# Count-matrix build of a graph kernel: seven visits per packed word, sender one-hots made on Pool

## What was changed

The packed word now holds seven visits (three bits each), and above them the group of its last visit, so one register load per word replaces three per ten visits. TensorE waits once per word until that group's bank has been zeroed. The 128 column one-hot is issued by GpSimd, with a semaphore of its own on which TensorE waits at each visit besides the one of VectorE. ScalarE zeroes a pair of banks right behind its copy, where it did so one pair later.

```diff
-AV = 2 * VB
-AB = NVA // AV
+AV = 7
+AB = -(-NVA // AV)
+ROOM_BIT = 3 * AV
...
@@ gpsimd
+            pool.wait_ge(s("keys_copied"), GA)
+            pool.wait_ge(s("fill_turned"), N_FILL)
+            for v in range(NVA):
+                if v >= HOTS:
+                    pool.wait_ge(s("visit_built"), v - HOTS + 1)
+                pool.tensor_scalar(src_hot(v), iota_h[:, NSRC:NSRC + P], KS[:, 1, v:v + 1], None, ALU.is_equal).then_inc(s("src_hot"), 1)
@@ scalar
-                if 1 <= j <= (SUBS - BANKS) // 2:
-                    act.wait_ge(s("pair_copied"), j)
-                    act.copy(banks(j - 1), zeros2).then_inc(s("banks_zeroed"), 2)
+                if j < (SUBS - BANKS) // 2:
+                    act.wait_ge(s("pair_copied"), j + 1)
+                    act.copy(banks(j), zeros2).then_inc(s("banks_zeroed"), 2)
@@ vector
-            dve.tensor_scalar(room_words, view(HB, 1200 + VB - 1, [[VB, 2 * AB]], 1).bitcast(I32), 1.0, None, ALU.add)
+            done(dve.tensor_scalar(bank_words, view(HB, 1200 + AV - 1, [[AV, AB]], 1).bitcast(I32), ROOM_BIT, None, ALU.logical_shift_left))
...
             for v in range(NVA):
                 if v >= HOTS:
                     dve.wait_ge(s("visit_built"), v - HOTS + 1)
-                dve.tensor_scalar(src_hot(v), iota_h[:, NSRC:NSRC + P], KS[:, 1, v:v + 1], None, ALU.is_equal)
                 dve.tensor_scalar(key_hot(v), iota_h[:, 0:KEYS], KS[:, 0, v:v + 1], None, ALU.is_equal).then_inc(s("visit_hot"), 1)
@@ tensor
             for k in range(AB):
-                word = pe.value_load(bank_words[0:1, k:k + 1])
-                rooms = [pe.value_load(room_words[0:1, 2 * k + i:2 * k + i + 1], min_val=1, max_val=SUBS) for i in range(2)]
-                for q in range(AV):
+                word = pe.value_load(bank_words[0:1, k:k + 1], min_val=0, max_val=(SUBS << ROOM_BIT) - 1)
+                pe.wait_ge(s("banks_zeroed"), (word >> ROOM_BIT) + 1)
+                for q in range(min(AV, NVA - AV * k)):
                     v = AV * k + q
-                    if q % VB == 0:
-                        pe.wait_ge(s("banks_zeroed"), rooms[q // VB])
                     pe.wait_ge(s("visit_hot"), v + 1)
+                    pe.wait_ge(s("src_hot"), v + 1)
                     pe.matmul(PSF[:, bass.ds(((word >> (3 * q)) & (BANKS - 1)) << 9, KEYS)], src_hot(v), key_hot(v), start=False, stop=False,
                               skip_group_check=True).then_inc(s("visit_built"), 1)
```

More of the change, by code:

```diff
@@ L80 @@
 assert GRP * NSRC >= NODES and all((s * 73 + 36) >> 11 == s * SUBW // NSRC for s in range(SUBS))
-assert NB * VB == NV and (NB - PEEL) % DEPTH == 0 and 24 <= SLOT and AB * AV == NVA and SUBS % 2 == 0
+assert NB * VB == NV and (NB - PEEL) % DEPTH == 0 and 24 <= SLOT and AV <= BANKS - 1 and AB * AV < GA * P and SUBS % 2 == 0
 def gnn_program(nc, x, edge_ids, last_dst, edge_attrs, species, w1a, w1b, b1, w2, row_params, wlr, wup,
@@ L181, in gnn_program @@
         bank_words = RX[0:1, WORD_AT:WORD_AT + AB].bitcast(I32)
-        room_words = RX[0:1, WORD_AT + AB:WORD_AT + 3 * AB].bitcast(I32)
-        end_words = RX[0:1, WORD_AT + 3 * AB:WORD_AT + 3 * AB + SUBS // 2].bitcast(I32)
+        end_words = RX[0:1, WORD_AT + AB:WORD_AT + AB + SUBS // 2].bitcast(I32)
         IDS_AT = NPAD + 340
@@ L788, in _ @@
             dve.wait_ge(s("merge_turned"), 1)
-            subs, some = HB[0:1, 1200:1200 + NVA].bitcast(I32), HB[0:1, 1800:1800 + AB].bitcast(I32)
+            subs, some = HB[0:1, 1200:1200 + AB * AV].bitcast(I32), HB[0:1, 1800:1800 + AB].bitcast(I32)
             dve.tensor_copy(subs[:, 0:4 * P], PS[0:1, 3, 0:4 * P])
-            done(dve.tensor_copy(subs[:, 4 * P:NVA], PS[0:1, 1, 3 * P:3 * P + NVA - 4 * P]))
+            done(dve.tensor_copy(subs[:, 4 * P:AB * AV], PS[0:1, 1, 3 * P:3 * P + AB * AV - 4 * P]))
             dve.tensor_copy(end_words, view(PS, 512 + P + 1, [[2, SUBS // 2]], 1))
-            dve.tensor_scalar(room_words, view(HB, 1200 + VB - 1, [[VB, 2 * AB]], 1).bitcast(I32), 1.0, None, ALU.add)
+            done(dve.tensor_scalar(bank_words, view(HB, 1200 + AV - 1, [[AV, AB]], 1).bitcast(I32), ROOM_BIT, None, ALU.logical_shift_left))
             for q in range(AV):
-                to = some if q else bank_words
+                to = some
                 done(dve.tensor_scalar(to, view(HB, 1200 + q, [[AV, AB]], 1).bitcast(I32), BANKS - 1, 3 * q, ALU.bitwise_and, ALU.logical_shift_left))
-                if q:
-                    done(dve.tensor_tensor(bank_words, bank_words, some, ALU.bitwise_or))
+                done(dve.tensor_tensor(bank_words, bank_words, some, ALU.bitwise_or))
             dve.memset(small[:, 7, :], 0.0).then_inc(s("words_made"), 1)
```

## What the kernel has to compute

```python
h = jnp.maximum(_layernorm(x), 0.0)
deg = jnp.maximum(segment_sum(ones, dst), 1.0)
res = tmp = h
for i in range(3):
    tmp = tmp + segment_sum(tmp[src], dst) / deg[:, None]
    res = res + tmp / (1.0 + i)
x = x + res
# then: mean of edge attributes + MLP, GATv2 attention, tensor-product convolution
```

## The kernel as it stood

| what | before |
|---|---|
| median of 3 runs | 2614.95 us |
| profiled execution | 2612.15 us |
| its span | 2610.3 us |
| granted TensorE clock, mean of the span | 0.747 |
| granted clock, 200 to 250 us | 0.67 |
| VectorE busy, share of the span | 71% |
| TensorE busy, share of the span | 70% |
| GpSimd busy, 90 to 408 us | 0.0 us |
| ScalarE, copy of a pair of banks (x100) | 825 ns each |

### Profiler output for the unedited kernel

How to read it: one execution, slowest core, us unless ns; L and a number is a source line. 1 busy time by engine, 2 the same in 40 slices (tenths; PEclk the granted TensorE clock), 3 DMA queues, 4 the chain that set the end, 5 groups by cost and what they waited for, 6 DMA issues and landing times.

```text
span 2610.3 us, 38129 instructions
## 1 busy us (share of the span) xinstructions
PE 1833.9 (70%) x10227; PEld 1464.4 (56%) x10227; DVE 1851.9 (71%) x5395; ACT 556.4 (21%) x1186; POOL 885.1 (34%) x886
## 2 busy tenths in 40 slices
PE   3666668999999999654333333248883878778877
PEld 2211117998998898443333333147772666666657
DVE  8877778998898771775555555686558777777775
ACT  1544441000000001210000000012222454444441
POOL 2000000000000000077777777450001777777770
PEclk9666668999999999865555555558785676776688
DMA  4333334552553455064444444324421222222220
GB/s 139 149 127 126 127 127 177 193 186 99 189 193 127 161 194 202 13 172 126 126 126 126 126 127 125 88 76 131 124 91 37 55 56 55 55 55 55 55 53 26
DMA packets 98720, 299.76 MB, mean 115 GB/s; under 512 B 21472, under 2 KB 48871, under 8 KB 86240
## 3 DMA queue, kind: packets, MB, share of 16 engines
q1 hardware_dynamic: 69566, 232.90, 25.9%
q0 software_dynamic: 27712, 63.56, 9.6%
q10 hardware_dynamic: 1250, 0.86, 0.1%
HBM read 220.27 MB, written 76.97 MB: 114 GB/s over the span
## 4 chain that ended last, share of the span: by engine, by line
PE 38%; POOL 27%; DVE 16%; issue 14%; DMA 2%; ACT 2%; SPq 1%; ACTq 0%; DVEq 0%; POOLq 0%
PE PS L1391 16%; POOL G L552 12%; POOL G L535 9%; PE PS L1356 6%; POOL SCR L535 6%; PE PS L1497 6%; DVE SCR L870 4%; PE PS L1345 3%; DVE G L869 3%; PE PS L1532 1%; PE PS L1500 1%; PE PS L1546 1%; DVE G L1135 1%; ACT PS L609 1%; DVE OH L858 1%
## 5 line engine op out<-in xcount | busy, mean ns | idle before, releaser
L535 POOL DMA_INDIRECT G<-table,src_idx x255 | 259.7, 1019 | 1125.8 <-DMA table<-RX 1048.4
L552 POOL DMA_INDIRECT G<-table,gather_idx x415 | 406.5, 979 | 372.9 <-DMA table<-RX 246.7
L1452 PE MATMUL PS<-RX,OH 128*128 x830 | 210.9, 439 | 308.1 <-DVE OH L1005 308.1
L1532 PE MATMUL PS<-SCR,OH 128*128 128x256 f32 x830 | 307.2, 541 | 101.1 <-DVE SCR L1245 100.9
L1452 PEld LDWEIGHTS PS<-RX,OH 128*128 128x128 f32 x830 | 187.1, 328 | 335.1 <-issue 334.3
L1532 PEld LDWEIGHTS PS<-SCR,OH 128*128 128x128 f32 x830 | 217.3, 272 | 160.3 <-DVE SCR L1245 114.3
L1391 PE MATMUL PS<-HB,RX 128*128 128x132 f32 (+1 forms) x2500 | 296.2, 280 | 6.7 <-DVE HB L925 5.7
L1391 PEld LDWEIGHTS PS<-HB,RX 128*128 128x128 f32 x2500 | 288.4, 193 | 10.3 <-DVE HB L925 5.8
L1345 PE MATMUL PS<-SCR,G 128*128 128x400 bf16 x590 | 211.4, 481 | 116.3 <-DVE SCR L870 51.4
L1345 PEld LDWEIGHTS PS<-SCR,G 128*128 128x128 bf16 x590 | 60.3, 102 | 267.2 <-issue 267.2
L869 DVE TENSOR_SCALAR G<-iota_h,OH 128x128 bf16<-128x128 int16 x590 | 147.4, 250 | 77.5 <-PE PS L1345 76.9
(11 more groups left out here) (311 smaller groups left out, 2798.2 us busy)
## 6 DMA issues: line engine op xcount, KB each, us to landing
RX<-adjacency SPq DMA_DIRECT2D x66, 1600.0 KB, 6.7
adjacency<-RX SPq DMA_DIRECT2D x25, 1600.0 KB, 5.2
RX<-gathered_rows SPq DMA_DIRECT2D x83, 320.0 KB, 2.9
gathered_rows<-G SPq DMA_DIRECT2D x51, 320.0 KB, 2.4
AT<-dst_in_block SPq DMA_DIRECT2D x83, 160.0 KB, 3.9
gathered_rows<-SCR SPq DMA_DIRECT2D x32, 320.0 KB, 2.4
G<-table,gather_idx POOLq DMA_INDIRECT x415
G<-table,src_idx POOLq DMA_INDIRECT x255, 2.8
```

What stands on the lines that cost most here:

```text
L535: pool.indirect_dma_start(score_rows(i)[:, q], None, tables[0], bass.IndirectOffsetOnAxis(ap=src_idx[:, v:v + 1], axis=0)).then_inc(s(f"sc ...
L552: pool.indirect_dma_start(G[:, p, q, :], None, tables[i], bass.IndirectOffsetOnAxis(ap=gather_idx[:, p, q:q + 1], axis=0)).then_inc(s(f"{n ...
L1452: ins = pe.matmul(view(PS, k % DEPTH * 1024 + 171 * q, [[1, XR_W]]), view(OH, (k % DEPTH * VB + q) * P, [[1, P]]), view(RX, b * XR_W, [[1, ...
L1532: ins = pe.matmul(PS[:, q, 0:MSG], OH[:, p, q, :], view(SCR, M_AT + (p * VB + q) * MSG, [[1, MSG]]), start=True, stop=True)
```

## Forecast, written ahead of the run

TensorE's issue was taken to bound the build: 253 us for words of seven, 277 with bank waits, about 300 with 24 for second waits, against 326: 26 us less, 2589 us. It predicted 2591 us, range 2563 to 2640.

## Measured

Slower: a run takes 1.4% more time than it did.

The kernel became slower: 2651.41 us (median of 6 runs, 2649.59 to 2654.3) against 2615.35 us, a ratio of 1.0142 with a 95% interval of 1.0129 to 1.0155, so about 37 us more.

What follows compares the result with a forecast made beforehand.

Steps and rivals of the forecast that it cites:

- Pool keeps up: In the build, Pool's 128 column comparison was put at about 0.35 us, enough for 0.51 us a visit if beside VectorE.
- Pool and VectorE exclude each other: Rival in the build: Pool's 0.35 us and VectorE's 0.319 us comparisons can't overlap, 0.67 us a visit; full exclusion, chance 0.1.
- The strongest way to slower: Pool's and VectorE's comparisons fully exclude each other: a visit 0.67 us, build 395 us, kernel 2684 us; chance 0.1.
- a partial exclusion: Rival in the build: Pool's and VectorE's comparisons exclude each other in part, which eats most of the gain; chance 0.25.
- the second wait: TensorE's second semaphore wait at each visit of the build, put without a profile row at 0.04 us, 24 us in all.
- the packed word: In the build, a word of seven visits with one register load costs 3.0 us; 84.3 words take 253 us.
- the old 24 us of bank waits: TensorE's waits for zeroed banks in the build, 23.7 us before, kept unchanged in the sum, making 277 us.

## Review

### Why the prediction was wrong

It forecast 2591 us, 24 us under the 2614.95 us before (its sum said 26), and the kernel became 37 us slower: 2651.4 us. The main cause is that GpSimd (Pool) needs 0.62 us for each 128 column comparison, where the build was to run at 0.51 us a visit. Two steps of the prediction failed, a rival of it was half right, and one sum held, in part by luck.

**Failed: Pool keeps up.** The prediction put Pool's comparison of 128 columns at 0.35 us, from a cast of 960 columns in 1460 ns (1.5 ns a column) and a fixed part of 0.1 to 0.2 us, and asked for no more than 0.51 us. Measured, it took 0.62 us a visit, and the chain of what ended last reads 363.68 us of Pool for 584 comparisons in a row: this is the main cause of the outcome. With VectorE's comparisons left out after the first 20 it still took 0.58 us, so it is Pool's own speed. With Pool's comparison made 256 columns wide in that kernel it took 0.90 us, so a column costs 2.5 ns and the fixed part is 0.26 us. Both were set too low, the column by 1.0 ns (0.13 us a visit) and the fixed part by some 0.1 us. A cast of floats was the nearest row but another operation on other types, taken without a second width to part its fixed cost from its slope. The Trainium skill, GPSIMD Engine Reference, "Elementwise — side-by-side cycle accounting", gives Pool about 2.6 cycles an element for a two-input addition, at 1.2 GHz an estimate of 2.2 ns, and 1.8 cycles for the best loop, an estimate of 1.5 ns; the 2.5 ns measured here for a comparison with one tensor input lie above both, and the measurement decides.

**Half right: Pool and VectorE exclude each other.** The strongest way to slower was named as that, with 0.67 us a visit and 2684 us, if each waited for the other's whole instruction, and a partial exclusion was held possible. A Pool that is too slow by itself was not among the rivals; that the measured 0.62 us lie near the 0.67 us is chance, since that sum took 0.35 us for Pool. The exclusion exists but is small between the comparisons: 0.62 us instead of 0.58 us, 23 us in the build (366.2 against 343.2 us). Once it was whole: during one addition of 3.49 us on VectorE, with both inputs in SBUF, Pool's comparison took 3.739 us and TensorE waited 3.24 us for it. That agrees with the Trainium skill, SBUF — State Buffer, "Who interferes with whom", by which such an addition blocks a Pool instruction that reads SBUF until it is done. So the price lay in Pool's speed and only a small part in the exclusion.

**Failed: the second wait.** Put at 0.04 us a visit without a row, it lengthens TensorE's step from 0.32 to 0.43 us. With both one-hots on VectorE the kernel took 2616.1 us with two waits a visit and 2567.0 us with one: 49 us, 0.083 us a visit, twice the estimate. In both kernels VectorE was 8 us or more ahead of TensorE in the median, so the difference is TensorE's. The sequencer has one more instruction in front of each visit, 590 of 51 ns; that is not the whole of the step's growth. The Trainium skill, Perfetto Trace Analysis, "Identifying Dependency Chains", says that an instruction with waits on several engines may get an EventSemaphore instruction put in front of it; the trace agrees, 590 of 51 ns. Had Pool kept up, this alone would have eaten the gain: the kernel with two waits and both one-hots on VectorE is 0.2% slower than the one before, ratio 1.0019 (1.001 to 1.0029).

**Held, in part by luck: the packed word.** The sum of a word of seven with one register load, plus the old 24 us of bank waits, was 277 us for the build. With the packed word and the earlier zeroing alone, both one-hots on VectorE and one wait a visit, it lasted 279.1 us and the kernel took 2567.0 us against 2610.8 us, ratio 0.9819 (0.9803 to 0.9836). The parts were not quite as told. A word's end cost 0.80 us over a visit's step (1.12 - 0.32), against the 0.76 us assumed; 84.3 words of six such steps and one end make 256 us. The bank waits fell from 23.7 to 8.7 us instead of staying; the earlier zeroing, from which the prediction took nothing, may have done that. In their place stand things that the sum didn't have, above all register loads that took longer than their median of 304 ns: 20 of the 85 took over 0.8 us. That the rest came to 23 us, where 24 us of bank waits had been put, is luck. How much of these 44 us is the word and how much the earlier zeroing is not shown by any run.

The costs don't add. The second wait costs 49 us where VectorE makes both one-hots, and taking away six of seven where Pool sets the pace gains only about 9 us (ratio 1.0142 with one per visit, 1.0107 with one per word), which is Pool's step of 0.605 us instead of 0.62; Pool costs about 75 us where TensorE has one wait a visit, but for one more a word beside Pool (ratios 0.9819 and 1.0107, of 2611 us) and 32 us where it has two (1.0019 and 1.0142). The slower of the two sets the visit: Pool's 0.62 us, or TensorE's issue, 0.53 us with two waits (six steps of 0.43 and an end of 1.12 us for seven visits) and a little on top.

### What to carry to other kernels

Before small operations go to Pool to relieve another engine, put their whole cost against the pace of the loop: here 0.26 us fixed and 2.5 ns a column made 0.58 us of an operation that held VectorE up by much less. In the kernel before, VectorE starts its 400 column comparison 0.16 us after the 128 column one, and the next visit 0.23 us after that:

```profile
80.39 0.25 DVE L869 TENSOR_SCALAR G<-iota_h,OH 128x128 bf16<-128x128 int16 x1
80.55 0.32 DVE L870 TENSOR_SCALAR SCR<-iota_h,OH 128x400 bf16<-128x400 int16 x1
80.78 0.25 DVE L869 TENSOR_SCALAR G<-iota_h,OH 128x128 bf16<-128x128 int16 x1
```

A producer on another engine also brings its consumer a second wait, and where the consumer is bound by issue that costs too, 0.08 us a visit here. The cheap part of this change, fewer register loads on the issuing engine and the earlier zeroing, was worth 44 us by the medians and was hidden by the two others.

### What the runs showed of the hardware that I had not expected

- A register load on TensorE's queue is dear: within a word weight loads start 0.32 us apart, and one load of a word with the wait on its bank makes it 1.12 us, three with that wait make it 2.04 us. The loads themselves take 0.30 us in the median and up to 0.95 us.
- A wait more in an issue-bound loop costs more than the 51 ns of its instruction: the step goes from 0.32 to 0.43 us in the trace.
- While the pace was Pool's, or TensorE's own with two waits a visit, the granted clock was 0.50 in the build from 90 us on; with one wait and both one-hots on VectorE it was 0.70 between 200 and 250 us, and 0.67 before. The clock is not what sets the build's length: in the kernel with one wait and both one-hots on VectorE, the median step within a word is 0.32 us at the lower level and 0.33 us at the upper.
- Pool and VectorE slow each other in both directions: Pool's comparison took 0.62 us beside VectorE's and 0.58 us without, and VectorE's 400 column comparison 352 ns in the mean beside Pool and 319 ns before. In all four kernels in which Pool compared, one of its comparisons took 3.66 to 3.74 us, and it began 0.2 to 0.6 us behind VectorE's addition of 3.5 us and ended after it.
